# Earlier front halves in separate banks, and attention output scaled behind the products

**Profiler page.** How to read it: one execution, slowest core, us unless ns; L and a number is a source line. 1 busy time by engine, 2 the same in 40 slices (tenths; PEclk the granted TensorE clock), 3 DMA queues, 4 the chain that set the end, 5 groups by cost and what they waited for, 6 DMA issues and landing times.

```text
span 806.1 us, 10106 instructions
## 1 busy us (share of the span) xinstructions
PE 635.3 (79%) x3963; PEld 414.6 (51%) x3963; DVE 474.1 (59%) x978; ACT 282.2 (35%) x489; POOL 345.9 (43%) x370
## 2 busy tenths in 40 slices
PE   8687345686778879889799898997969787877875
PEld 4465213554544557666455666755445454544553
DVE  5533236777555799786668689675656548322314
ACT  3232223123235344346254343552522341232240
POOL 9000116777612677770317777503077775000000
PEclk9675766599588799999799899997999999799997
DMA  4000232333323233330423333204233332000000
GB/s 131 1 1 27 72 86 79 100 97 104 118 66 91 72 100 104 99 103 23 131 63 102 98 92 98 73 1 125 59 100 101 99 100 72 27 0 1 0 1 27
DMA packets 52118, 57.30 MB, mean 71 GB/s; under 512 B 39810, under 2 KB 40680, under 8 KB 51944
## 3 DMA queue, kind: packets, MB, share of 16 engines
q0 software_dynamic: 16224, 42.13, 17.6%
q1 hardware_dynamic: 35848, 14.55, 6.3%
HBM read 45.96 MB, written 10.69 MB: 70 GB/s over the span
## 4 chain that ended last, share of the span: by engine, by line
PE 32%; POOL 31%; issue 14%; DVE 13%; DMA 5%; ACT 4%; SPq 1%; POOLq 0%; DVEq 0%
POOL g2t L533 29%; PE ps L1179 4%; PE ps L1384 3%; PE ps L1457 3%; POOL k L521 2%; PE ps L1428 2%; PE ps L1312 2%; PE ps L1320 2%; PE ps L1407 2%; DVE g2t L999 2%; PE ps L1242 1%; PE ps L1480 1%; ACT paT L727 1%; PE ps L1450 1%; DMA table2b<-y 1%
## 5 line engine op out<-in xcount | busy, mean ns | idle before, releaser
L533 POOL DMA_INDIRECT g2t<-table2b,idx x144 | 146.9, 1020 | 81.4 <-issue 81.4
L533 POOL DMA_INDIRECT g2t<-table2a,idx x144 | 146.8, 1019 | 80.9 <-issue 61.6
L1179 PE MATMUL ps<-identb 128*128 128x512 bf16 x401 | 106.4, 399 | 7.7 <-DMA identb<-in_identb 2.5
L999 DVE TENSOR_TENSOR g2t<-g2t,w 128x1152 f32<-128x1152 f32 x64 | 84.0, 1354 | 38.9 <-DMA g2t<-table2b,idx 23.2
L521 POOL DMA_INDIRECT k<-table,idx x32 | 31.1, 972 | 169.2 <-DMA table<-y 160.7
L1457 PE MATMUL ps<-paT,va 128*128 128x256 f32 x256 | 68.1, 426 | 7.6 <-ACT paT L727 7.6
L1179 PEld LDWEIGHTS ps<-identb 128*128 128x128 bf16 x401 | 39.5, 102 | 57.7 <-issue 17.4
L1428 PE MATMUL ps<-ka,qa 128*128 128x512 f32 x128 | 64.6, 629 | 3.4 <-ACT pa L713 2.7
L1457 PEld LDWEIGHTS ps<-paT,va 128*128 128x128 f32 x256 | 53.5, 214 | 19.5 <-ACT paT L727 11.0
L1450 PE MATMUL ps<-wt,pa 128*128 128x128 f32 x256 | 42.4, 289 | 24.9 <-ACT paT L727 23.5
L1050 DVE TENSOR_REDUCE nmx<-ps 128x1 f32<-128x1024 f32 x32 | 39.1, 1221 | 36.0 <-PE ps L1428 36.0
(11 more groups left out here) (229 smaller groups left out, 1050.1 us busy)
## 6 DMA issues: line engine op xcount, KB each, us to landing
table<-y SPq DMA_DIRECT2D x16, 256.0 KB, 3.7
g2t<-table2a,idx POOLq DMA_INDIRECT x144
g2t<-table2b,idx POOLq DMA_INDIRECT x144
x<-in_x SPq DMA_DIRECT2D x4, 512.0 KB, 3.5
table2a<-y SPq DMA_DIRECT2D x8, 256.0 KB, 3.7
table2b<-y SPq DMA_DIRECT2D x8, 256.0 KB, 3.7
out<-yo SPq DMA_DIRECT2D x4, 512.0 KB, 3.6
wt<-in_weights SPq DMA_DIRECT2D x1, 1218.5 KB, 6.2
```

The source lines that it names most:

```text
L533: g.indirect_dma_start(out=g2t[:, t % SLOTS, tap, :], out_offset=None, in_=table2[b % 2], in_offset=bass.IndirectOffsetOnAxis(ap=idx2[:, b ...
L999: last = v.tensor_tensor(gv[:, part, :], gv[:, part, :], wv[:, part, :].to_broadcast([P, 2 * TAPS, CH]), ALU.mult)
L1179: mm(ps[:, bank, :].rearrange("p (n k) -> p n k", k=P), identb[:, :], identb[:, :].unsqueeze(1).to_broadcast([P, BANK // P, P]), start=Tru ...
```

**Starting point.**

| what | value |
|---|---|
| median of three executions | 810.37 us (802.52 to 814.37) |
| the profiled execution's own time | 807.9 us |
| its span in the trace | 806.1 us |
| TensorE busy, of the span | 635.3 us (79%) |
| VectorE busy | 474.1 us (59%) |
| GpSimd busy | 345.9 us (43%) |
| ScalarE busy | 282.2 us (35%) |
| filler products, TensorE | 106.4 us in 401 |
| chain that ended last, by engine | TensorE 32%, GpSimd 31%, issue 14%, VectorE 13% |

**Computes.**

```python
x = reference_inputs            # (4, 128, 32, 32), float32
# layer 0: window attention (8x8 windows, 8 heads), then an MLP
normed = _layernorm(win, ln1_g, ln1_b)
q, k, v = split(normed @ in_w.T + in_b)
attn = softmax(einsum('bhsd,bhtd->bhst', q, k) / sqrt(dh))
win = win + einsum('bhst,bhtd->bhsd', attn, v) @ out_w.T + out_b
y = y + silu(_layernorm(y) @ fc1_w.T + fc1_b) @ fc2_w.T + fc2_b
# layer 1: two deformable convolutions (1x1, then 3x3), each with bilinear gathers at computed positions
h = _bn_lrelu(_dcnv2(x, w_off1, b_off1, w1, b1, 1, 0), ...)
h = _bn_lrelu(_dcnv2(h, w_off2, b_off2, w2, b2, 3, 1), ...)
x = x + h
# layer 2: group norm, attention over all 1024 pixels
scores = einsum('bcm,bcn->bmn', q, k) * scale
prob = softmax(scores, axis=-1)
x = x + einsum('bmn,bcn->bcm', prob, v)
# layer 3: criss-cross attention over the pixel's column and row
attn = softmax(concatenate([energy_H, energy_W], axis=-1), axis=-1)
out = gamma[0] * (out_H + out_W) + x
```

**Modification.** The front half of a batch starts when the present batch's MLP output is ready, not when its second logits are; batch 0 uses banks 5 to 7 beside its own, later batches put theirs into banks 0 and 1 up to the scores, and the step that transposes their first probabilities waits for the logits. The first gather's target has memory of its own. The offsets of the second deformable convolution move from banks 0 and 1 to banks 2 and 3. The keys of the window attention are evicted by ScalarE. In the large attention the query scale goes into the eviction, the probabilities are transposed as the exponential leaves them, each tile is multiplied with pixels in the partitions, ScalarE scales the product by the reciprocal, and two tiles are transposed back together. The last batch's attention uses banks 0 to 4 as well, with two pairs of score banks. ScalarE copies three, not two, of the four diagonal blocks of the criss-cross attention. The orders of all engines are new, and the filler strings hold 373 products in place of 401.

```diff
 ORDERS = {
     "SP": (
-        "100211320231323"
+        "100211322033123"
...
+    "cp0700003071001000000033361dj26m0004100070100000",
+    "0310005cj0220000001120000711hf0020f0210000010",
+    "030610020000101002402000000526001000000e631b2",
+    "4500202012100002003002205011a0000000000000000",
...
-        g1t = k2[:, :, :, :].rearrange("p w e s -> p (w e s)").rearrange("p (t e) -> p t e", t=TILES)
+        g1t = sb("g1t", [P, TILES, PATCH])
...
-        paT = sb("paT", [P, 2, TILES, 2 * P])
+        paT = sb("paT", [P, 2, TILES, P])
+        oq = sb("oq", [P, 2, C])
...
+        def s_bank(b, g):
+            return YB if b == first and g % 2 else 0
+
+        def pT_bank(b, jj):
+            return YB + 2 if b == first and jj else 2
+
+        def as_bank(b, m):
+            return 0 if b == last_b and m % 2 else YB
+
+        def apT_bank(b, hf):
+            return 2 if b == last_b and hf else YB + 2
+
+        def n_bank(b, n):
+            return n if b != first and n < 2 else 2 + n % 2
+
+        def qk_bank(b, hf):
+            return 2 * hf if b == first else 0
+
+        def ao_at(b, m):
+            return ps[:, 3 if b == last_b else YB + 2, 0:P]
+
+        def aoT_at(b):
+            return ps[:, GB if b == last_b else YB, 0:2 * P]
+
+        def aqkv_bank(b, n, hf):
+            return ((YB, YB + 1), (YB + 2, 0) if b == last_b else (YB + 2, YB),
+                    (1, 2) if b == last_b else (YB + 1, YB + 2))[n][hf]
...
+                    act.wait_ge(k_ready, at(k_ready, b, hf + 1))
+                    for e in range(2):
+                        last = sc.activation(k2[:, 8 * hf:8 * hf + 8, e, :],
+                                             ps[:, qk_bank(b, hf) + 1, :].rearrange("p (w s) -> p w s", s=S), ACT.Identity,
+                                             bias=(BK0, BK1)[e], scale=hb[:, e:e + 1])
+                    last.then_inc(k_sb, 1)
...
+                for n, (dst, bias, scale, ready, done) in enumerate(
+                        ((qa, BQA, C ** -0.5, aq_ready, aq_sb), (ka, vcol("bk2"), 1.0, ak_ready, ak_sb))):
...
                 for m in range(TILES):
+                    for hf in range(2):
+                        act.wait_ge(a_pT, at(a_pT, b, 2 * m + hf + 1))
+                        sc.copy(paT[:, m % 2, 4 * hf:4 * hf + 4, :],
+                                ps[:, apT_bank(b, hf), :].rearrange("p (t k) -> p t k", k=P)).then_inc(a_pT_sb, 1)
+                        yield
                     if m + 1 < TILES:
                         a_exp_of(m + 1)
                         yield
-                    for hf in range(2):
-                        act.wait_ge(a_pT, at(a_pT, b, 2 * m + hf + 1))
-                        if m >= 4 and m % 2 == 0 and not hf:
-                            act.wait_ge(a_o, at(a_o, b, m // 2 - 1))
-                        o = P * (m % 2)
-                        sc.copy(paT[:, (m // 2) % 2, 4 * hf:4 * hf + 4, o:o + P],
-                                ps[:, YB + 2, :].rearrange("p (t k) -> p t k", k=P)).then_inc(a_pT_sb, 1)
-                        yield
+                    act.wait_ge(a_rden, at(a_rden, b, m + 1))
+                    act.wait_ge(a_o, at(a_o, b, m + 1))
+                    sc.mul(oq[:, m % 2, :], ao_at(b, m), rden[:, m % 2:m % 2 + 1]).then_inc(a_on, 1)
+                    yield
...
-                    v.tensor_reduce(nmx[:, s:s + 1], banks(YB, 2), AX_X, ALU.max).then_inc(dve_own, 1)
-                    dve.wait_ge(dve_own, own())
-                    v.tensor_scalar(nmx[:, s:s + 1], nmx[:, s:s + 1], -C ** -0.5, None, ALU.mult).then_inc(a_max, 1)
+                    v.tensor_reduce(nmx[:, s:s + 1], banks(as_bank(b, m), 2), AX_X, ALU.max,
+                                    negate=True).then_inc(a_max, 1)
...
-                    v.reciprocal(rden[:, s:s + 1], den[:, s:s + 1]).then_inc(dve_own, 1)
-                    dve.wait_ge(dve_own, own())
-                    v.tensor_scalar(pa[:, s, :], pa[:, s, :], rden[:, s:s + 1], None, ALU.mult).then_inc(a_probs, 1)
+                    v.reciprocal(rden[:, s:s + 1], den[:, s:s + 1]).then_inc(a_rden, 1)
...
-                    pe.wait_ge(logits, at(logits, b - 1))
+                    pe.wait_ge(x2_ready, at(x2_ready, b - 1))
...
+                    if b and g + jj == 0:
+                        pe.wait_ge(logits, at(logits, b - 1))
...
+                def a_probs_T(m, hf):
+                    if m == 0 and (hf == 0 or b == last_b):
+                        pe.wait_ge(av_sb, at(av_sb, b, 2))
+                    elif b == last_b:
+                        pe.wait_ge(a_pT_sb, at(a_pT_sb, b, 2 * m + hf - 1))
+                    elif hf:
+                        pe.wait_ge(a_pT_sb, at(a_pT_sb, b, 2 * m + 1))
+                    else:
+                        pe.wait_ge(a_on, at(a_on, b, m))
+                    if hf == 0:
+                        fill(b, YB + 2)
+                        pe.wait_ge(a_exp, at(a_exp, b, m + 1))
+                    for t in range(4):
+                        px = slice(P * (4 * hf + t), P * (4 * hf + t + 1))
+                        last = tr(ps[:, apT_bank(b, hf), P * t:P * (t + 1)], pa[:, m % 2, px], ident)
+                    last.then_inc(a_pT, 1)
+
+                def a_out(m):
+                    pe.wait_ge(a_pT_sb, at(a_pT_sb, b, 2 * m + 2))
+                    if b == last_b and m:
+                        pe.wait_ge(a_on, at(a_on, b, m))
+                    for t in range(TILES):
+                        last = mm(ao_at(b, m), paT[:, m % 2, t, :], va[:, t, :], start=(t == 0), stop=(t == TILES - 1))
+                    last.then_inc(a_o, 1)
+
+                def a_out_T(q):
+                    if b == last_b and q:
+                        pe.wait_ge(x4_ready, at(x4_ready, b, q))
+                    elif b != last_b:
+                        pe.wait_ge(a_exp, at(a_exp, b, min(2 * q + 3, TILES)))
+                    pe.wait_ge(a_on, at(a_on, b, 2 * q + 2))
+                    for i in range(2):
+                        last = tr(aoT_at(b)[:, P * i:P * (i + 1)], oq[:, i, :], ident)
+                    last.then_inc(a_oT, 1)
+
                 a_scores_of(0)
...
                 a_scores_of(0)
                 yield
+                if b == last_b:
+                    a_scores_of(1)
+                    yield
                 for m in range(TILES):
...
+                    a_probs_T(m, 0)
+                    yield
+                    if b != last_b and m + 1 < TILES:
                         a_scores_of(m + 1)
                         yield
-                    for hf in range(2):
-                        if m == 0 and hf == 0:
...
+                    a_out(m)
+                    yield
+                    if b != last_b and m % 2:
+                        a_out_T(m // 2)
+                        yield
```

More of the change, by code:

```diff
@@ L756, in batch @@
                 act.wait_ge(c_pT, at(c_pT, b))
-                for n in range(2):
+                for n in range(3):
                     last = sc.copy(bd[W * n:W * (n + 1), :, W * n:W * (n + 1)],
@@ L1129, in batch @@
                 dve.wait_ge(c_pT, at(c_pT, b))
-                for n in range(2, 4):
+                for n in range(3, 4):
                     last = v.tensor_copy(bd[W * n:W * (n + 1), :, W * n:W * (n + 1)],
@@ L1213, in batch @@
                 for hf in range(2):
-                    fill(b, 2 * hf)
-                    pe.wait_ge(xn_ready, at(xn_ready, b, hf + 1))
-                    mm(ps[:, 2 * hf, :], in_wg[:, 0:C], xn[:, half_of(hf)], start=True, stop=True).then_inc(q_ready, 1)
-                    mm(ps[:, 2 * hf + 1, :], in_wg[:, C:2 * C], xn[:, half_of(hf)],
+                    if b == first:
+                        fill(b, 2 * hf)
+                    elif hf:
+                        pe.wait_ge(q_sb, at(q_sb, b, 1))
+                        fill(b, 0)
+                    pe.wait_ge(xn_ready, at(xn_ready, b, hf + 1))
+                    mm(ps[:, qk_bank(b, hf), :], in_wg[:, 0:C], xn[:, half_of(hf)],
+                       start=True, stop=True).then_inc(q_ready, 1)
+                    if b != first and hf == 0:
+                        pe.wait_ge(xn_ready, at(xn_ready, b, 2))
+                    elif b != first:
+                        pe.wait_ge(k_sb, at(k_sb, b, 1))
+                    mm(ps[:, qk_bank(b, hf) + 1, :], in_wg[:, C:2 * C], xn[:, half_of(hf)],
                        start=True, stop=True).then_inc(k_ready, 1)
@@ L1220, in batch @@
                 for hf in range(2):
-                    if hf == 0:
-                        pe.wait_ge(q_sb, at(q_sb, b, 1))
+                    if b == first and hf == 0:
+                        pe.wait_ge(folded, 1)
+                    elif b == first:
+                        pe.wait_ge(swb_ready, 1)
+                    elif hf == 0:
+                        pe.wait_ge(q_sb, at(q_sb, b, 2))
                     else:
-                        pe.wait_ge(k_sb, at(k_sb, b, 1))
```

(55 more changed lines are left out.)

179 lines of the change are left out of this document (94 added, 85 removed).

**Outcome.** Faster: a run takes 10.1% less time than it did.

The kernel after takes 724.27 us (median of four executions, 719.43 to 730.32), the kernel before 806.44 us (median of four executions, the three named at the start and one more). The ratio is 0.899, with a 95% interval of 0.890 to 0.908: faster by 82 us. Some executions here fall into a slower state with a lower granted clock; medians in this text are over all executions, ratios and intervals over the fast ones alone.

What follows compares the result with a forecast made beforehand. GpSimd's gathers and the front half feeding them were taken to pace the first batches, attention alone the last. Savings of 25 + 5 + 18 = 48 us bring 810 to about 762 us, range 735 to 800.

Steps and rivals of the forecast that it cites:

- The start of batch 1: While batch 0 prepares its gathers, batch 1's first transposes to first scores (28 us) can move forward; 25 us counted.
- The feared delay of batch 0: In the in-order queues, the early front half would delay batch 0's offsets and indices, helping eat up the gains.
- The middle: Between 266 and 584 us, TensorE busy 279 of 318 us; filled gaps and fewer fillers save only 5 us.
- The last attention: In the last batch, two pairs of banks and no scaling before transposes cut 70 to about 52 us: 18 less.
- The doubled number of narrower products: In the attention, more but narrower products move the same columns, so they were given nothing.
- The scaling: In the last attention, scaling before the transposes is one more wait in series, 0.75 us, for each of 8 tiles.
- The case for the other side: Batch 0's offsets and indices delayed, last attention's clock under 0.95: about 830 us; 0.09 for over 2% slower.

**Why the prediction was wrong in size and where.**

The forecast was 762 us, from 735 to 800, as a sum of three terms: 25 us from the earlier front half of batch 1, 5 us in the middle, 18 us in the last attention. The direction was right; the kernel took 724 us, 11 us under the range, and gained 82 us where 48 were forecast.

**Main cause.** Most of the gain comes from the attention over 1024 pixels, in every batch, and not from the front halves. With the woven orders fitted anew to each form by a search, the kernel with the new attention and late front halves took 741.9 us against 796.5 us for the kernel with neither change, 54.6 us less: 25 us ahead of the last gather and 29 us behind it. The earlier front halves alone took 776.4 us, 20.1 us less. Added to the new attention they were worth 6.0 us with refitted orders, which is within the noise, and 17.6 us if the kernel's own orders are taken (724.3 us). The 20.1 us are a low price, as that form had no filler products in its last attention and lost 11 us there to a granted clock of 0.75 in place of 0.95; the estimate without that loss is 31 us.

**The start of batch 1 (25 us): right mechanism, somewhat too large.** The forecast let batch 1's first transposes and scores, 28 us of them, run ahead while batch 0 prepares its gathers. They end 41 us earlier (109.7 against 150.7 us). Batch 1's second gathers start 18.7 us earlier. With refitted orders the early front halves alone moved that start by 14.3 us, and beside the new attention not at all (262.2 against 260.3 us). The feared delay of batch 0 did come, and was hidden: the wait between batch 0's two runs of gathers grew from 19.3 to 23.7 us, with batch 1's scores now standing among its offset products on TensorE, but its first gathers began 5.7 us earlier (90.0 against 95.7 us), so its second ones start no later (123.5 against 124.9 us).

**The middle (5 us): the step that failed.** The forecast said that TensorE, busy 279 of 318 us between the starts of batch 1's and batch 3's second gathers, leaves little to gain, as earlier fronts only swap places with the tails, and that the 5 us come from filled gaps and fewer fillers. The stretch shrank from 317.4 to 285.0 us: 32.4 us, six times the term. Fewer fillers had no part in it (34.0 us of them before, 34.8 us after). TensorE's busy time in the stretch fell from 278.7 to 257.8 us all the same, at a granted clock of 0.95 in place of 0.92, so a busy TensorE was no bound. What the forecast priced at nothing are the attentions of the batches before the last. With the new attention and late front halves the last gather was issued 25 us earlier (644.7 against 669.6 us, refitted orders both), where TensorE was busy 12.8 us less and idle 12.1 us less. That the fronts mostly swap places is borne out in part: beside the new attention they brought the last gather forward by 14 us, and 10 us of it were given back behind it.

Why the new attention helps there is open. One part is seen, the order within ScalarE's queue: in the old form the exponential of the next tile stood ahead of the copies of the present one. Two rows of ScalarE and two of TensorE, from the last attention of the kernel before:

```profile
739.42 1.11 ACT L713 ACTIVATE pa<-ps,nmx 128x1024 f32<-128x1024 f32 x1 [2.58 <-DVE nmx L1052]
...
740.53 0.57 ACT L727 COPY paT<-ps 128x512 f32<-128x512 f32 x1
```

```profile
737.78 0.60 PE L1450 MATMUL ps<-wt,pa 128*128 128x128 f32 x4
741.16 0.66 PE L1450 MATMUL ps<-wt,pa 128*128 128x128 f32 x4 [2.78 <-ACT paT L727]
```

The transposes were done at 738.4 us and ScalarE was idle, but their copy began only at 740.5 us, behind the exponential that waited for its maximum, and TensorE lost 2.78 us. The Trainium skill, page TensorE: Matmul & The Clock Gate, section "Step-by-step: what each phase is for", says that TensorE is the only engine that reorders, and there only weight loads; the trace agrees, as the ready copy did not overtake the waiting exponential. Ahead of the last gather TensorE's idle time before such transposes fell from 12.4 to 7.0 us with the new attention (refitted orders both), so the order accounts directly for some 5 of the 25 us at most. It was not tried by itself.

**The last attention (18 us): right mechanism, mis-sized.** It fell from 70 to 41 us, 29 us less. The 40.5 us of real work on TensorE was read well (38.0 us after), but an allowance of some 11 us for waits that would stay was too large: TensorE is busy 38.0 of 41 us, and its scores wait for nothing. With the last batch held to banks 5 to 7, and so to one pair of score banks, the stretch took 58 us and the kernel 744.3 us, so the extra banks are worth 17 to 20 us. The doubled number of narrower products was rightly given nothing: 16 instructions of the output products take 1.95 us for one tile, where 16 took 3.72 us for two.

**The scaling (0.75 us a tile).** The forecast counted it as one wait in series. Put back into the kernel after, it cost 41.5 us with unchanged orders but only 4.1 us with refitted ones, which is within the noise. The Trainium skill, page VectorE: DVE Perf Modes, section "Mode 2×_2P — use both read ports for one tensor", says that an fp32 operation on one tensor in SBUF can run at twice the rate, and that an operand in PSUM rules this out. The trace agrees in direction only: scaling 1024 elements in SBUF took 753 ns, the maximum over as many in PSUM 1221 ns, a factor of 1.6. It was the cheaper of VectorE's two passes.

**The case for the other side** (830 us: a clogged queue and a lower clock) did not come: the last attention has a granted clock of 1.00, up from 0.95, without fillers. Both halves are real for other forms. The old attention without fillers ran at 0.75. And the new attention alone and the early front halves alone, with orders carried over from another form, took 851 and 859 us, with gathers that waited 52 and 76 us for slots that VectorE freed late, though not for offsets and indices.

What stays open: the share of the removed fillers in the shorter last attention (14.5 us of them lay there; they were not put back), and what makes up the 25 us of the new attention ahead of the last gather. The orders come from a search that fits some forms better than others: gathers waited 29.8 us for late slots in the refitted kernel before and 6.7 us in the one with the new attention, and the kernel after ran 11.6 us slower with refitted strings than with its own. So differences of that size between refitted forms may be of the orders; the 54.6 us are well above it, the 6.0 us are not.

**What to carry to other kernels.**

In a kernel with fixed queues, the order is part of the code: undoing one edit without refitting it prices mostly the misfit (41.5 us here) and not the edit (4.1 us). Where fillers keep the clock up, give the compared forms the same ones: the old attention took 80.7 us without them and 69.8 us with them. Price an edit in a repeated stage in every batch, and not only in the last one, where it is easiest to see: here 25 of 54.6 us lay in the batches before. A busy engine is no proof that a stretch can't shrink: TensorE was busy 279 of 317 us and the stretch lost 32 us. And work brought forward pays at the end only as far as nothing grows behind it: the early front halves alone brought the last gather forward by 49 us and 27 us of it were given back.

**What the runs showed of the hardware that was not expected.**

In the batches where the second table is what these gathers wait for last, GpSimd starts them 6.7 to 8.4 us after the table has landed. In the chain of waits after, the table ends at 385.92 us and the next entry is

```profile
385.92 8.34 issue
...
524.24 8.36 issue
```

with the first gather at 394.25 us and at 532.60 us; before, the same pieces were 7.38, 6.90 and 6.70 us. Nothing in the profile ends that time, and gathers that follow one another are 1.25 us apart. It shows in batches 1 to 3 before and in batches 2 and 3 after; its cause is open.
